# Score and maximum matmuls on all 128 rows of the array, and a build-time order that charges changes of tiling (two attention layers, one batch element per core)

### Which function is being tuned?

```python
# layer 1: causal attention, 8 heads of 64, rotary embedding, no biases
y = layernorm(x)
q, k, v = y @ Wq.T, y @ Wk.T, y @ Wv.T            # 1024 x 512 each, q and k rotated
p = softmax(causal(q @ k.T / 8))                  # per head
x = x + layernorm((p @ v) @ Wo.T)
# layer 2: full attention inside the batch element, 8 heads of 16
# tokens 0-255 use 128 features of the normed input, 256-511 use 64, 512-767 use 32, 768-1023 use 16
z = layernorm(layernorm(x)) * norm_w + norm_b
q, k, v = z[:, :m] @ w[:, :m].T + b               # m = 128, 64, 32, 16 by token quarter
a = softmax(q @ k.T * 128 ** -0.5) @ v
f = a[:, :m] @ o_w[:m, :m].T + o_b[:m], padded with zeros, plus the layer's own input
x = x + layernorm(f)
```

### Which lines change?

- The second score matmul of layer 1 uses all 128 rows of `[:, 1]`. Rows 64 to 127 of the keys are set to ones, rows 64 to 127 of the queries to zero at the start (row 64 of the queries gets minus the maximum afterwards, as before). The memsets cover 64 partitions instead of one, and there is a new one for the queries on DVE.
- The scores and maxima of layer 2 use all 128 rows. For half 0 of the queries, a new item `clear` sets the whole tile to zero on POOL after the last `rot` and all of layer 1's `V` have read it, and the query copies wait for it. Half 1 of the queries gets a tile of its own (`qs1`), whose rows from 64 on are set to zero at the start.
- As row 64 takes part in a maximum now, the second half's maxima come out less the first half's, and DVE's join of the two becomes max(late, 0) + early, in one instruction as before.
- `list_schedule` knows the tiling of each item (`mode_of`) and adds 0.12 us (`SWITCH`) to the start of a PE part that changes it. `PULL`, `SLACK` have new values, so the order of all engines is new.
- `sum1` waits for the last addition of each of the two heads, and the order keeps the additions of one step and head in sequence on POOL.

The diff; the new table `PULL` is left out.

```diff
-ONES = [("ones", c) for c in range(2)]
+ONES = [("ones", c) for c in range(2)] + [("clear",)]
...
-    "masks": (0.48,), "consts": (1.5,), "ones": (0.2,),
+    "masks": (0.48,), "consts": (1.5,), "ones": (0.2,), "clear": (2.7,),
...
             if (c, w) == (0, "q"):
-                out["S"] += [(i, "P") for i in [ROTS[-1]] + values(0) + values(1)]
+                out["S"].append((("clear",), "G"))
...
+        if k == "unit1" and item[2] >= 2:
+            out["G"].append((item[:2] + (item[2] - 1, item[3]), "G"))
...
-            out["P"].append((UNITS[first_unit(n + 1) - 1], "G"))
+            out["P"] += [(UNITS[first_unit(n + 1) - 2 + h], "G") for h in range(2)]
...
+    if k == "clear":
+        out["G"] += [(i, "P") for i in [ROTS[-1]] + values(0) + values(1)]
...
+def mode_of(item):
+    k = item[0]
+    if k in ("pv2", "top1", "turn1", "top2"):
+        return "128x32"
+    if k in ("v2p", "proj2") and item[1]:
+        return "32x128"
+    return {"pv1": "128x64", "repeat": "32x64"}.get(k, "128x128")
+SWITCH = 0.12
...
+                if e == "P" and mode is not None and mode_of(p[0]) != mode:
+                    start += SWITCH
                 key = (start, -behind[p])
...
-SLACK, RESERVED = 1.5, 1
+SLACK, RESERVED = 1.08, 1
...
-        qs = [qs0[:, 0:6 * HALF], steps[:, H2 * HALF:H2 * HALF + HALF + QUARTER]]
+        qs = [qs0[:, 0:6 * HALF], sb("qs1", [P, HALF + QUARTER], F32R)[:]]
...
-                    sp.wait_ge(m_ready, max(after("m_ready", i) for i in [ROTS[-1]] + values(0) + values(1)))
+                    sp.wait_ge(cleared, 1)
...
                 if k == "top1":
                     n = item[1]
+                    sp.wait_ge(ones_set, 1)
...
-                    pe.wait_ge(ones_set, 1)
+                    pe.wait_ge(ones_set, 2)
...
-                    last = mm(d, kx[0:D1 + 1, 1, key], q[0:D1 + 1, 1, m0:], start=False, stop=True)
+                    last = mm(d, kx[:, 1, key], q[:, 1, m0:], start=False, stop=True)
...
-                    last = mm(s[:, to:to + n], ks[kh][0:TERMS + 1, h, key * P:(key + 1) * P],
-                              qs[a][0:TERMS + 1, q0:q0 + n], start=True, stop=True, skip_group_check=True)
+                    last = mm(s[:, to:to + n], ks[kh][:, h, key * P:(key + 1) * P], qs[a][:, q0:q0 + n],
+                              start=True, stop=True, skip_group_check=True)
...
-                    pe.wait_ge(sum_done, after("sum_done", UNITS1[first_unit(n + 1) - 1]))
+                    pe.wait_ge(sum_done, max(after("sum_done", UNITS1[first_unit(n + 1) - 2 + h]) for h in range(2)))
...
-                    last = mm(m[:, :], qs[a][0:TERMS, strip * P:(strip + 1) * P], ks[b][0:TERMS, head2(a, strip), :],
+                    last = mm(m[:, :], qs[a][:, strip * P:(strip + 1) * P], ks[b][:, head2(a, strip), :],
                               start=True, stop=True)
...
+            def clear():
+                pool.wait_ge(m_ready, max(after("m_ready", i) for i in [ROTS[-1]] + values(0) + values(1)))
+                nc.gpsimd.memset(qs[0].bitcast(F32), 0.0).then_inc(cleared, 1)
...
+            pool.wait_ge(const_done, CONSTS - 2)
+            ms(k0[D1:, :, 1, :].bitcast(F32), 1.0).then_inc(const_done, 1)
             pool.wait_ge(const_done, CONSTS - 1)
-            ms(k0[D1:D1 + 1, :, 1, :].bitcast(F32), 1.0).then_inc(const_done, 1)
+            ms(qs[1][TERMS:].bitcast(F32), 0.0).then_inc(const_done, 1)
...
-                    last = V.tensor_tensor(run2[:, a, at], mx2[:, a, 0, at].bitcast(F32), mx2[:, a, 1, at].bitcast(F32),
-                                           ALU.max)
+                    early, late = (mx2[:, a, kh, at].bitcast(F32) for kh in range(2))
+                    if a:
+                        last = V.tensor_tensor(run2[:, a, at], early, late, ALU.max)
+                    else:
+                        last = V.scalar_tensor_tensor(out=run2[:, a, at], in0=late, scalar=0.0, in1=early, op0=ALU.max,
+                                                      op1=ALU.add)
...
-            V.memset(k1[D1:D1 + 1, :, :, 1, :].bitcast(F32), 1.0).then_inc(ones_set, 1)
+            V.memset(qq[D1:, :, :, 1, :].bitcast(F32), 0.0).then_inc(ones_set, 1)
+            V.memset(k1[D1:, :, :, 1, :].bitcast(F32), 1.0).then_inc(ones_set, 1)
```

More of the change, by code:

```diff
@@ L467, in list_schedule @@
     freed_by = {}
+    mode = None
     for _ in range(len(parts)):
@@ L485, in list_schedule @@
         free[e] = end
+        if e == "P":
+            mode = mode_of(item)
         if e == "P" and takes_bank(item):
@@ L531, in increments @@
         out["pow_done"] = 1
+    if k == "clear":
+        out["cleared"] = 1
     if k == "resid":
@@ L541 @@
 PULL = {
-    "V 0": 47.5, "V 1": 2.2, "V 2": 80.3, "V 3": -24.0, "V 4": -19.9, "V 6": 4.7, "V 7": -6.9, "add 0": -1.1,
-    "add 1": 11.7, "aoT": 0.5, "consts": -65.6, "fproj 0": 3.9, "fproj 1": 3.0, "masks": 81.8, "max1 0": -72.7,
[23 rows of a table removed]
+    "V 0": 19.2, "V 1": -4.3, "V 2": 3.8, "V 4": -19.3, "V 5": -1.3, "V 6": -51.6, "V 7": 3.1, "add 0": 39.3,
+    "add 1": -26.5, "aoT": 2.0, "clear": 23.1, "consts": -30.0, "fproj 0": 1.3, "fproj 1": -66.9, "masks": 1.0,
[23 rows of a table added]
 }
-SLACK, RESERVED = 1.5, 1
+SLACK, RESERVED = 1.08, 1
 def takes_bank(item):
@@ L577 @@
 SEMS = ("s_ready", "exp_done", "sum_done", "pv_done", "m_ready", "evac_done", "vec_done", "rope_done", "link",
-        "pow_done", "added")
-RAISED_BY = dict(zip(SEMS, "PAGPPAVGVGG"))
+        "pow_done", "added", "cleared")
+RAISED_BY = dict(zip(SEMS, "PAGPPAVGVGGG"))
 AFTER = {}
@@ L692, in routed_kernel @@
         sems = {n: semaphore(n) for n in SEMS}
-        s_ready, exp_done, sum_done, pv_done, m_ready, evac_done, vec_done, rope_done, link, pow_done, added = (
+        s_ready, exp_done, sum_done, pv_done, m_ready, evac_done, vec_done, rope_done, link, pow_done, added, cleared = (
             sems[n] for n in SEMS)
@@ L712, in routed_kernel @@
         STACKED1, MAXROW1, MAXROW2 = 16 * 4, 16 * 2, 16
-        WEIGHTS, CONSTS = 16, 5
+        WEIGHTS, CONSTS = 16, 6
         def bank_of(item):
@@ L1319, in _ @@
                     resid(item)
+                elif item[0] == "clear":
+                    clear()
         @block.vector
```

### What does the profiler show before the change?

How to read it: one execution, slowest core, us unless ns; L and a number is a source line. 1 busy time by engine, 2 the same in 40 slices (tenths; PEclk the granted TensorE clock), 3 DMA queues, 4 the chain that set the end, 5 groups by cost and what they waited for, 6 DMA issues and landing times.

```text
span 378.6 us, 6062 instructions; the slowest of 8 cores (368.9 to 378.6 us)
## 1 busy us (share of the span) xinstructions
PE 332.1 (88%) x1594; PEld 196.8 (52%) x1594; DVE 181.6 (48%) x388; ACT 122.3 (32%) x235; POOL 120.0 (32%) x144
## 2 busy tenths in 40 slices
PE   0476689999999999999889999999879979999980
PEld 0465567667766567556534543467436443334540
DVE  3775757546455614985535402043612485332044
ACT  2343123332222443234244432201674303333550
POOL 5142338435311974874036454410120000000011
PEclk9998889999669999889969985555965555555595
DMA  6928387371200033033240100000002300000002
GB/s 138 265 50 202 83 182 156 86 166 31 55 3 2 10 77 83 0 84 88 58 104 8 30 1 0 0 5 0 2 0 64 71 1 1 0 2 0 1 2 56
DMA packets 14611, 20.49 MB, mean 54 GB/s; under 512 B 3068, under 2 KB 6834, under 8 KB 14578
## 3 DMA queue, kind: packets, MB, share of 16 engines
q1 hardware_dynamic: 14578, 20.10, 22.9%
HBM read 3.81 MB, written 0.52 MB: 11 GB/s over the span
## 4 chain that ended last, share of the span: by engine, by line
PE 75%; DVE 7%; DMA 7%; SPq 5%; issue 3%; ACT 1%; POOL 1%; DVEq 0%; POOLq 0%; ACTq 0%
PE attn L901 12%; PE ring L1046 9%; PE ring L883 8%; PE ring L914 7%; PE ring L985 6%; PE attn L934 6%; PE ring L884 5%; PE ring L973 4%; PE ring L999 4%; PE ring L1011 3%; DMA steps<-hilo 3%; PE ring L1019 2%; DMA x<-x_dram 2%; PE ring L1029 2%; DMA k<-hilo 2%
## 5 line engine op out<-in xcount | busy, mean ns | idle before, releaser
L1115 ACT ACTIVATE probs<-ring 128x512 f32<-128x512 f32 (+1 forms) x140 | 77.4, 574 | 134.3 <-PE ring L886 58.2
L1259 POOL TENSOR_TENSOR probs<-probs 128x256 f32<-128x256 f32 (+2 forms) x64 | 58.5, 917 | 33.7 <-ACT probs L1115 29.3
L1467 DVE TENSOR_REDUCE mx<-ring 128x1 fp32r<-128x512 f32 x60 | 39.5, 688 | 55.2 <-PE ring L1046 55.2
L1422 DVE TENSOR_REDUCE mx<-ring 128x1 f32<-128x512 f32 x64 | 37.0, 587 | 26.6 <-PE ring L985 15.9
L1288 POOL TENSOR_TENSOR rstd<-var,neghalf 128x4 f32<-128x4 f32 (+1 forms) x8 | 9.8, 1228 | 124.5 <-DVE var L1358 124.5
L901 PE MATMUL attn<-probs,v 128*64 128x512 f32 (+3 forms) x192 | 47.8, 596 | 1.6 <-ACT probs L1115 1.6
L1272 POOL TENSOR_TENSOR rqk<-rtmp 128x256 f32<-128x256 f32 x32 | 24.3, 765 | 44.9 <-DVE rtmp L1400 34.5
L985 PE MATMUL ring<-k,steps 128*128 128x512 f32 (+2 forms) x64 | 28.7, 471 | 10.5 <-DMA steps<-hilo 6.9
L934 PE MATMUL attn<-probs,v 128*32 128x256 f32 (+1 forms) x176 | 26.6, 675 | 3.8 <-ACT probs L1115 2.5
L883 PE MATMUL ring<-steps,k 128*128 128x512 f32 (+2 forms) x64 | 29.3, 458 | 0.0
L1400 DVE TENSOR_TENSOR rtmp<-ring,rope 128x512 f32<-128x512 f32 x32 | 21.8, 687 | 14.3 <-PE ring L973 11.1
(11 more groups left out here) (133 smaller groups left out, 531.6 us busy)
## 6 DMA issues: line engine op xcount, KB each, us to landing
steps<-hilo SPq DMA_DIRECT2D x24, 256.0 KB, 3.9
steps<-hilo SPq DMA_DIRECT2D x24, 128.0 KB, 3.7
k<-hilo SPq DMA_DIRECT2D x8, 256.0 KB, 3.6
steps<-hilo SPq DMA_DIRECT2D x18, 64.0 KB, 2.0
rope<-rope_in_dram SPq DMA_DIRECT2D x2, 512.0 KB, 10.4
k<-hilo SPq DMA_DIRECT2D x8, 128.0 KB, 3.5
k<-hilo SPq DMA_DIRECT2D x16, 64.0 KB, 2.0
ot<-wqk_dram SPq DMA_DIRECT2D x1, 768.0 KB, 11.7
```

The costliest lines, as they stand in the source:

```text
L1115: nc.scalar.activation(probs[:, SLOT_OF[u], c0:c1], bank_of(item)[:, c0:c1], ACT.Exp, scale=SCALE1 if item[0] == "unit1" else SCALE2).then ...
L1259: add(a[:, q0:], a[:, q0:], probs[:, SLOT_OF[u], c0:c0 + HALF - q0], ALU.add).then_inc(sum_done, 1)
L1422: last = V.tensor_reduce(dst[:, HT * h + qb:HT * h + qb + 1], m[:, 0:w], AX_X, ALU.max)
L1467: last = V.tensor_reduce(mx2[:, a, b, strip:strip + 1], m[:, :], AX_X, ALU.max)
```

### How long did it take before?

| | us |
|---|---|
| median of two runs | 385.26 (380.42 and 390.11) |
| the profiled execution | 380.09 |
| its span, from first to last instruction of the slowest core (core 2) | 378.6 |
| spans of the eight cores | 368.9 to 378.6 |
| mean granted clock of TensorE, core 2 | 0.781 |
| busy: PE, DVE, ACT, POOL | 332.1, 181.6, 122.3, 120.0 |

### What happened to the run time?

The edit saved 9.3% of the run time.

The changed kernel takes 344.4 us (median of 11 runs, 343.4 to 345.7), the kernel before 388.1 (median of 10, 379.1 to 392.6). The ratio of the two is 0.907, 95% interval 0.904 to 0.911: 9% faster. Executions in which the cores of one die ran behind the other's, or which took over 1.5% longer than the kernel's fastest, are left out of the ratios and of the medians in the table of experiments (e6 has no others). What is left of the kernel before lies at 379 to 380 us, so the gain is some 35 us. The profiled execution of the changed kernel took 344.8 us, its span is 343.3.

A forecast was written before the change was run, and what follows sets the result against it. TensorE was taken to bound the kernel, for a third of the span at half speed. Savings of 15, 5, 5, 9 and 3 us, less 1 us for new work, took 380.1 to 344 us (range 324 to 371).

The forecast's parts named there:

- Rows raise the level: On TensorE, rows in use and gaps between matmuls decide which clock level is granted, 1.2 or 2.4 GHz.
- The price of a row tiling: Between 64-row maxima and 65-row scores, each change of tiling costs 0.19 us at high and 0.29 at low clock.
- the first rival: The clock stays at 1.2 GHz where it is and only tiling changes go: 368 us, chance 0.12.
- The second layer's terms: 15 us saved from 313.8 to 346.6 us, 5 from 346.6 to 359.9, 5 from 294 to 313.8.
- Rival 3: The clock also stays up in the stretches left out (248 to 264, 278 to 294, 97 to 114): 326 us, chance 0.15.
- The 9 us from 226.8 to 264.3: Scores, PV and maxima up to 248.8 us fall from 22 to 13 us: 9 saved (3 to 12).
- Before 226 us: Fuller score matmuls may keep some of the clock up there: 3 us saved (-5 to 9).
- The new order: The order of all engines, with all pulls new: taken at 0, between -6 and +8 us.
- The new work: Added memsets, the clearing on POOL and added waits, mostly hidden: 1 us added (0 to 5).
- Rival 2: The clock goes up but drops again as PE outruns DVE and ACT and idles: 361 us, chance 0.16.
- Rival 4: The new order makes PE wait and the clock fall between 114 and 226 us: slower, 390 us, chance 0.06.
- Rival 5: The clock is taken down because more of the array works on all eight cores: 385 us, chance 0.03.

The follow-up runs named there:

- e6: Order of the kernel before with scores on 128 rows, but maxima on 64; 359.6 to 368.4 us, one die's cores behind the other's each time.
- e1: Changed kernel with the scores of both layers and the maxima on 65 instead of 128 rows; 370.8 us.
- e4: e3 with the scores of both layers and the maxima on 65 instead of 128 rows; 366.9 us.
- e3: Changed kernel's instructions, all scores and maxima on 128 rows, in the order of the kernel before, clearing put behind POOL's first residual; 339.7 us.
- e5: e3 with only the second score matmul of the first layer back on 65 rows; 349.7 us.
- e7: e3 with the second layer's projections on 128 rows as well; 336.4 us.
- e2: Changed kernel with scores on 65 rows and maxima on 64, joined as in the kernel before; 397.1 us.

### Why was the prediction right, and where it wasn't?

The time was right, 344 against 344.4 us, and so was the mechanism in the second layer; that the number fits so closely is luck, as terms that were off cancel.

- **The bound** was right: TensorE at half clock in the second layer. With it lifted, the three pieces from 294 us on save 26.4 us on the median core.
- **Rows raise the level** was right, and is shown by e1 against the changed kernel and e4 against e3: 26 and 27 us at equal tilings and equal orders. Where the rows are few and weren't changed, the clock stayed at 0.50 on core 0 (270 to 285 us), as forecast, and is 0.65 on the median core.
- **The price of a row tiling**: 0.72 us from start to start became 0.24 and 0.22. Taken alone (e4) the tilings are worth 12 us, as the first rival said, 368 against 366.9 us. The Trainium skill says in TensorEngine Tiling (Array Packing), section Key Properties, that changing the mode drains the engine; the rows on changes, 0.19 and 0.29 us dearer, agree. The doubling by tiles side by side, which I weighed against the change, isn't missed: e4, in the full tiling, is 12 us faster than the kernel before, which ran its 64-row matmuls one after another.
- **The second layer's terms** were right: 15, 5 and 5 were forecast, 17.2, 4.8 and 4.4 came on the median core, and 1.1 us in the few-row projections where I took nothing. The stretch with 17.2 ran at 97% PE on core 0, not at my 77%. Its sum counted five PV groups of 1.94 us, 9.7 us; the earlier trace rows has 8.83, as the fifth has only 256 columns. Rival 3's sum is a slip too: 344 less 20 is 324, not 326.
- **The 9 us from 226.8 to 264.3** are the step that failed. I read the half clock of core 2 as that of the kernel; on the other seven cores the piece ran at 0.79 to 0.85 and had little to give. The median core saved 0.3 us there, and 2.0 in the old order (e3), below my lower bound of 3. Cores 1 and 7, as late as core 2 at the output projection (260 us), had their half clock earlier.
- **Before 226 us** two terms were mis-sized with opposite signs. With the old order 7.5 us are saved up to the last full score tiles, not 3, and e5 gives all of it back: it is the rows of the first layer. The new order, which I took at 0 within -6 and +8, costs 4.7 us in all (e3) and 6.1 in this piece, so that 1.4 are left. Both terms together, 12 us forecast up to the output projection, came to 3.7 us on the median core and to 11.3 in the old order.
- **The slowest core**: its span fell by 35.3 us, the median of the cores' spans by 32.5 (373.2 to 340.7), as the kernel before had its slowest core further behind. The forecast of 36 was set against the slowest.
- **The new work**: hidden, as forecast. DVE's two memsets end at 6.5 us, and the statistics of the first half of x start 2.5 us later than in the earlier trace rows (1.9 forecast), but those of the second half come when their data does:

```profile
1.77 2.62 DVE L1584 MEMSET steps<- 64x3072 f32 x1 [1.77 <-PEq L1593]
4.76 1.76 DVE L1585 MEMSET steps<- 64x2048 f32 x1 [0.38 <-issue]
6.56 0.87 DVE L1380 BATCH_NORM_STATS2 st<-x 128x6 f32<-128x128 f32 x4
...
8.72 0.87 DVE L1380 BATCH_NORM_STATS2 st<-x 128x6 f32<-128x128 f32 x4 [0.26 <-DMA x<-x_dram]
```

- The clearing took 2.66 us on POOL, almost 60 us before the query copies went out; nothing waited for it:

```profile
123.09 2.66 POOL L1303 MEMSET qs<- 128x3072 f32 x1 [0.47 <-PE ring L998]
```

- **Rival 2** (PE outruns the others and the clock falls back) happens in one place, the 15 maxima in a row, where DVE is busy 12.8 of 15.4 us and the clock is 0.61; it costs nothing there, as e3 has 0.82 in that piece and takes 15.9 us. **Rival 3**, the clock up in the few-row stretches as well, needs their rows changed (e7), and then the time of that piece hardly moves. **Rival 4**, a worse order, is half true: it is worse by 4.7 us with all rows and by some 18 us with the rows of before (e2). **Rival 5** didn't come in the changed kernel, whose clock is only at 0.50 or 1.00 on every core. But the 0.81 that the prediction names shows up in two experiments, in the dense stretches of cores 4 and 5 of e5 (from 258 us on) and 6 and 7 of e7 (from 246 us on), beside cores of the same die at 1.00. Cores 5 and 6 of e5:

```profile
302.00:335.00 33.00, 30.42 (x187) 16.58 (x190) 14.10 (x37) 21.20 (x41) 0.95 (x1) 0.81 0.01 1
...
302.00:335.00 33.00, 27.48 (x198) 15.24 (x197) 16.37 (x51) 20.06 (x41) 1.02 (x1) 1.00 0.03 9
```

Core 5's scores and maxima in turn took 17.1 us, core 6's 15.5. So the full level isn't safe in these dense stretches; what takes it away wasn't tried.

### What carries over to other kernels?

Look at the granted clock by stretches before counting instructions; where it is low although TensorE is busy throughout, ask how many rows of the array its matmuls use. Padding a contraction with zeros to 128 rows made no matmul longer here and gave back 26 to 27 us, and it kept matmuls in one tiling, another 12. Read the clock of a stretch on several cores before pricing it: here one core's half-clock stretch stood for 9 us that the others didn't have. When an order is searched again together with a change, run the old order with the change as well: here it was the better one.

### What did the runs show of the hardware that I hadn't expected?

- Zeros count: rows on which one of the two operands is all zeros (the moving queries of the scores, the stationary queries of layer 2's maxima) are what lifted the mean granted clock of die 0 from 0.812 (e1) to 0.876 (the changed kernel).
- One row can cost more than 63: maxima on 65 instead of 128 rows cost about 3 us, on 64 instead of 65 some 11 more on the faster die, with the changes of tiling.
- The gains by rows don't add: 10.0, 3.3 and 5.1 us singly, 27.2 us together.
- The cores of one kernel don't share their half-clock stretches: the same piece ran at 0.50 on core 2 and at 0.79 to 0.85 on the other seven.
- There is a level between: 0.81 on two cores of a die in e5 and e7, with 1.00 on the other two.
